# Attention block: the second maximum tile of each block moved behind the scores

### Which function is being tuned?

```python
h = group_norm(x, norm_w, norm_b)
qkv = jnp.einsum('oc,bcl->bol', qkv_w, h.reshape(B, C, L)) + qkv_b[None, :, None]
# reshaped to q, k, v: B x 8 heads x 1024 x 64
attn = jax.nn.softmax(jnp.einsum('bnqd,bnkd->bnqk', q, k) * scale, axis=-1)
h = jnp.einsum('bnqk,bnkd->bnqd', attn, v)
h = jnp.einsum('oc,bcl->bol', proj_w, h) + proj_b[None, :, None]
return h.reshape(B, C, H, W) + x
```

### What was edited?

In TensorE's order the second maximum tile of a block is issued behind the two score tiles, ahead of the values. In VectorE's order its reduction stands between the two additions of the block. Nothing is added or left out.

```diff
@@ TensorE, pair()
                     maximum(t, par, b, 0, qkv)
                     scores(t, par, u)
                     scores(t, par, u + 1)
+                    maximum(t, par, b, 1, qkv)
                     grouped = norm and b in (2, 4)
                     if grouped:
                         side_read(*side_before(t, b))
@@
                     elif before:
                         values(t - 1, 1 - par, 2 * LT - 2)
                         values(t - 1, 1 - par, 2 * LT - 1)
-                    maximum(t, par, b, 1, qkv)
                     if side_groups(t)[b]:
                         target, group = side_groups(t)[b]
@@ VectorE, pair()
                     shifted(t, 2 * b)
+                    maximum(t, b, 1, qkv)
                     shifted(t, 2 * b + 1)
-                    maximum(t, b, 1, qkv)
                     if b == 1 and before:
                         inverses(t - 1)
```

### What does the profiler show before the change?

How to read it: one execution, slowest core, us unless ns; L and a number is a source line. 1 busy time by engine, 2 the same in 40 slices (tenths; PEclk the granted TensorE clock), 3 DMA queues, 4 the chain that set the end, 5 groups by cost and what they waited for, 6 DMA issues and landing times.

```text
span 3661.3 us, 66195 instructions
## 1 busy us (share of the span) xinstructions
PE 3497.7 (96%) x23852; PEld 1449.2 (40%) x23852; DVE 2754.1 (75%) x2791; ACT 1972.2 (54%) x2413; POOL 2736.8 (75%) x1407
## 2 busy tenths in 40 slices
PE   1899999999999999999999999999999999999995
PEld 1333444444444344443444344344444444444332
DVE  7677777777777777777777777777777777777772
ACT  1355555555555555555555555555555555555452
POOL 1377878877877777877877777777787787787775
PEclk9999999999999999999999999999999999999998
DMA  2011121122222212212212122112112122221112
GB/s 93 18 48 36 53 71 53 56 68 60 61 58 59 57 62 59 63 55 60 65 53 63 61 54 70 54 53 71 54 53 71 55 54 68 59 56 50 48 53 75
DMA packets 215376, 213.04 MB, mean 58 GB/s; under 512 B 122080, under 2 KB 122336, under 8 KB 215008
## 3 DMA queue, kind: packets, MB, share of 16 engines
q1 hardware_dynamic: 215008, 208.37, 20.0%
HBM read 173.15 MB, written 34.61 MB: 57 GB/s over the span
## 4 chain that ended last, share of the span: by engine, by line
PE 83%; DVE 6%; DMA 4%; issue 4%; POOL 2%; ACT 1%; SPq 0%; DVEq 0%; POOLq 0%
PE pv L503 22%; PE side L411 9%; PE maxes L458 9%; PE side L413 8%; PE side L412 8%; PE score L489 5%; PE score L487 5%; PE score L485 5%; PE side L423 3%; PE side L424 3%; PE side L425 3%; DMA shift<-neg_rows 2%; DVE neg_max L840 2%; PE pv L513 2%; DVE prob_all L856 2%
## 5 line engine op out<-in xcount | busy, mean ns | idle before, releaser
L941 POOL TENSOR_TENSOR key_sums_all<-key_sums_all,prob_all 128x1024 f32<-128x1024 f32 x768 | 1811.9, 2359 | 385.1 <-ACT prob_all L623 343.2
L840 DVE TENSOR_REDUCE neg_max<-maxes 128x2 f32<-128x1024 f32 x1018 | 1244.4, 1222 | 632.2 <-PE maxes L458 627.3
L623 ACT ACTIVATE prob_all<-prob_all,exp_bias 128x1024 f32<-128x1024 f32 x1024 | 1162.2, 1146 | 985.0 <-DVE prob_all L856 977.9
L856 DVE TENSOR_TENSOR prob_all<-score,shift 128x1024 f32<-128x1024 f32 x1024 | 1202.5, 1216 | 143.1 <-DMA shift<-neg_rows 121.9
L503 PE MATMUL pv<-prob_all,v 128*64 128x512 f32 x4096 | 995.5, 607 | 0.0
L938 POOL TENSOR_TENSOR key_sums_all<-prob_all 128x1024 f32<-128x1024 f32 x128 | 301.6, 2356 | 423.1 <-ACT prob_all L623 423.1
L458 PE MATMUL maxes<-k_hi,q_hi 64*128 64x512 f16 x2036 | 415.1, 404 | 39.4 <-DVE neg_max L840 36.0
L503 PEld LDWEIGHTS pv<-prob_all,v 128*64 128x64 f32 x4096 | 249.2, 136 | 467.6 <-issue 465.1
L485 PE MATMUL score<-q_hi,k_hi 64*128 64x512 f16 x2048 | 391.6, 378 | 3.7 <-DVE prob_all L856 3.7
L489 PE MATMUL score<-q_hi,k_lo 64*128 64x512 f16 x2048 | 392.6, 379 | 0.0
L487 PE MATMUL score<-q_lo,k_hi 64*128 64x512 f16 x2048 | 391.8, 378 | 0.0
(11 more groups left out here) (112 smaller groups left out, 3281.3 us busy)
## 6 DMA issues: line engine op xcount, KB each, us to landing
shift<-neg_rows SPq DMA_DIRECT2D x256, 256.0 KB, 4.3
denom<-inverse_sums SPq DMA_DIRECT2D x256, 128.0 KB, 2.9
x_res<-in_x SPq DMA_DIRECT2D x128, 256.0 KB, 5.0
out_y<-y_tile SPq DMA_DIRECT2D x128, 256.0 KB, 2.2
x_norm<-in_x SPq DMA_DIRECT2D x58, 512.0 KB, 5.1
z_cols<-z_rows SPq DMA_DIRECT2D x256, 2.0 KB, 2.1
prob_all<-in_L_conv_qkv_w SPq DMA_DIRECT2D x3, 1024.0 KB, 13.0
o_hi<-in_x SPq DMA_DIRECT2D x4, 512.0 KB, 5.3
```

What stands on the lines that cost most here:

```text
L623: act.activation(prob[u % SLOTS], prob[u % SLOTS], ACT.Exp, bias=exp_bias[:, 0:1], scale=SCALE).then_inc(s_exp, 1)
L840: dve.tensor_reduce(neg_max[qh][:, :, j, kh], bank[:], AX_X, ALU.max, negate=True).then_inc(s_maxed, 1)
L856: dve.tensor_tensor(prob[u % SLOTS], score[u % 2][:], shift[qh][:], ALU.add).then_inc(s_sub, 1)
L941: pool.tensor_tensor(acc, acc, prob[u % SLOTS], ALU.add).then_inc(s_pool, 1)
```

### How long did it take before?

| | before |
|---|---|
| median of three runs | 3661.13 us |
| the profiled execution, its own time | 3663.15 us |
| its span in the profile | 3661.3 us |
| mean granted TensorE clock | 0.992 |
| TensorE matmuls busy | 3497.7 us, 96% of the span |
| VectorE busy | 2754.1 us, 75% |
| GpSimd busy | 2736.8 us, 75% |
| ScalarE busy | 1972.2 us, 54% |
| chain that ended last, TensorE's share | 83% |
| the same, VectorE's share | 6% |

### Did it help?

Run time went up by 1.2%.

The kernel with the change takes 3704.69 us, the median of four runs (3704.2 to 3707.93), against 3661.16 us for the kernel before beside it. The ratio is 1.0122, with a 95% interval of 1.0104 to 1.0139: about 44 us slower.

A forecast was written before the change was run, and what follows sets the result against it. TensorE was taken to bound the kernel; a block of 1.74 + 0.31 + 1.87 = 3.92 us against 3.84 us, over about 495 blocks, adds 44 us to 3661 us: 3705 us, range 3682 to 3732 us.

The forecast's parts named there:

- The main cause: In every block TensorE stands 0.20 us: second maximum tile starts 1.74 us after the first, scores fill only 1.54 us.
- What was given back: By issue alone, moving the second maximum tile beside the scores, products of its shape, would gain 0.12 us a block.
- From the second maximum tile to the values: In each block after the change, this stretch on TensorE takes 0.31 us, as from score to values.
- The first pairs: The first pairs, like the last pair, are bound elsewhere and were given no change in time.
- The multiplication by equal blocks: About 495 of the 512 blocks each take 0.09 us more, some 44 us in all.
- The later second addition, held to be free: On VectorE, three quarters busy and waiting for TensorE, a block's later second addition should cost nothing.
- The strongest way to the other side: VectorE's handover is hidden, only the saved 0.12 us a block remains: about 3602 us; faster by over 0.2%: chance 0.09.

### Why was the prediction right, and where its steps were off?

The prediction was 3705 us (3682 to 3732), and the kernel took 3704.69 us. Its mechanism is the one that the runs show. That the two agree within a microsecond is partly luck: 0.09 us for each block gives 40 us for the 55 pairs in the middle and 2 us up to the end of the fourth pair; measured were 48 us more and 6 us less. The two misses, of 8 to 9 us each, cancel.

- **The main cause.** The kernel has a single PSUM tile for the maxima, so the second maximum tile can't start until VectorE has reduced the first. The prediction took 1.74 us for that from the first tile to the second and set it against 1.54 us of score products that cover it: 0.20 us of standing in a block. The trace has 1.73 us and a gap of 0.19 us. With the reduction of the first tile cut to half of its columns, and thereby from 1.23 us to 0.69 us, the gap is gone and the kernel takes 3610.55 us (ratio 0.9834); the same cut in the old order leaves 3651.36 us. With only one score tile to cover the reduction, the kernel takes 4007.66 us. So the loss is shown to be this wait.
- **What was given back.** A maximum tile between the values and the side product costs 0.34 us, and among the scores 0.22 us. The prediction took 0.12 us a block for it, and with the wait away a block was 0.12 us shorter up to its side product. Over the whole kernel the change of order is then worth 40.8 us, or 0.08 us in each of 495 blocks, and a pair is 0.7 us shorter; part of the gain goes into a new wait for the side bank (12.3 us in 56 waits). This gain is real, and smaller than the wait for the reduction that comes with it. The products on either side have other tile shapes (64 rows of TensorE's array in the maxima and scores, 128 rows by 64 columns in the values, 128 by 128 in the side products), and a step between shapes took 0.31 to 0.34 us where one within a shape took 0.22 us. The Trainium skill, on its page "TensorEngine Tiling (Array Packing)", section "Key Properties", says that a change of tiling mode drains TensorE; the traces fit this, with about 0.1 us more at each of these borders, though no run here shows the draining itself.
- **From the second maximum tile to the values.** The prediction took 0.31 us, read from score to values. Behind a wait for the reduction it was 0.34 us; with the wait away it was 0.31 us. The block came out at 3.94 us against the predicted 3.92 us, which over 495 blocks is 10 us more. The prediction had rounded its 0.08 us a block up to 0.09 us, which hid half of that.
- **The first pairs.** This step failed. The prediction gave nothing to the blocks without a side product and 0.09 us to the others, and the second to fourth pairs are 5.4 us shorter in sum. Their sixth and eighth blocks have no output projection, so the next first maximum tile follows closely on the second, and TensorE stood before the change until the second was reduced (1.97 us in one of them). With the second tile reduced earlier, TensorE stood 0.74 us there, and the two blocks took 4.74 and 4.86 us instead of 5.88 and 5.99 us. With TensorE's half of the change alone they kept their length, so this gain is VectorE's half. The first block of these pairs is shorter too, 8.16 us instead of 9.18 us.
- **The multiplication by equal blocks.** The commonest length of a pair grew by 0.78 us, 43 us over 55 pairs, but these pairs grew by 48.2 us. The other 5 us lie in pairs that were longer than most anyway. TensorE's waits for GpSimd's low halves of the output (`o_lo`) grew by more than that, from 6.7 us to 15.2 us; nearly all of them are in the first pair of an image. With TensorE's half of the change alone they are 5.6 us, so their growth comes with VectorE's half. Why other long pairs became shorter was not tried.
- **The later second addition, held to be free.** In the whole change this held only within what can be measured: with TensorE's half alone the kernel has a ratio of 1.0105 (1.0086 to 1.0125), with both halves 1.0122 (1.0104 to 1.0139). As a general statement it was wrong: with VectorE's half alone the kernel takes 3745.06 us, ratio 1.0200. The second exponential, and behind it the copy that frees the side bank, comes too late, so that TensorE waits 1.05 us in one block of each pair (59.5 us in 57 waits), and the waits for `o_lo` grow to 28.2 us. In the whole change the copy is in time by 0.14 us in the median, where it was 0.73 us before. By the traces, what rescues it is the early second maximum tile: VectorE does not have to wait for it, so the additions are less late, and the next user of the side bank comes 0.44 us later in its block.
- **The strongest way to the other side**, 3602 us or 59 us less if the handover were hidden, needs the reduction to be out of the way. The kernel with the shorter reduction took 3610.55 us, 58 us less than the kernel before beside it. The mechanism is that one, but the size agrees by chance: 17.5 us come with the shorter reduction in the old order too, and 40.8 us with the change of order.

### What carries over to other kernels?

Before moving one of two users of a single buffer toward the other, take the distance from start to start of the two where nothing stands between them, and compare it with the work that will cover it; here 0.2 us too little, in about 500 blocks, turned a gain of 41 us into a loss of 44 us. Such a wait hardly shows as idle time of the products, as their modelled ends overlap it: count the waits of the weight loads and subtract starts. When an engine that is not the bottleneck gets a new order, follow what stands behind the delayed instruction in the next engine's order, down to the buffer that it frees.

### What did the runs show of the hardware that was not expected?

The 1.73 us from one maximum tile to the next are made of three parts: 0.45 us from the first maximum product's start to the start of the reduction, 1.23 us of reduction, and 0.05 us from its end to the next product. Half of the columns took 0.69 us, which gives an estimate of 0.15 us of the reduction of 1024 elements that does not depend on their number (2 x 0.69 - 1.23, as a straight line through the two sizes). From a maximum tile to the values it was 0.34 us where the tile had waited for the reduction, and 0.31 us where it had not.
